# Score matmuls interleaved one by one, and the load for quantisation moved ahead in the DMA queue

### What is the reference?

```python
# L1 attention: x is the layer-normed h; the scale is one number for all 32 sequences
scale = jnp.maximum(jnp.max(jnp.abs(x)) / 127.0, 1e-08)
xq = jnp.clip(jnp.round(x / scale), -128.0, 127.0) * scale
Q, K, V = xq @ Wq + bq, xq @ Wk + bk, xq @ Wv + bv        # 12 heads of 16
z = einsum('bhnd,bhmd->bhnm', Q, K) * LOG2E
z = z - jnp.max(z, axis=-1, keepdims=True)
zi = jnp.floor(z); p = jnp.exp2(zi) * (1.0 + (z - zi))
ctx = (p / p.sum(-1, keepdims=True)) @ V
h = h + ctx @ Wo + bo
# L1 feed-forward
h = h + gelu(layernorm(h) @ in_weight.T + in_bias) @ out_weight
```

### What does the change do?

Three edits. In `load_quant`, the wait before batch b's load asks for all three signalled pieces of the quantisation of batch b-1 instead of the first. In SyncE's step, `load_quant(b + 4)` stands ahead of the load of `x_stack` and the store and load of the rows of maxima instead of behind them. In TensorE's step, the order of each four matmuls goes from scores, scores, shifted, shifted to shifted, scores, shifted, scores.

```diff
-                def load_quant(b, first=False):
-                    if not first:
-                        sp.wait_ge(xq_ready.sem, xq_ready.nth(b - 1, 1))
+                def load_quant(b):
+                    sp.wait_ge(xq_ready.sem, xq_ready.before(b))
                     sp.dma_start(h1[:], h3_dram[b]).then_inc(qx_landed.sem, 16)
...
                     if e is not None:
                         store_out(e)
+                    if n4:
+                        load_quant(b + 4)
                     if n2:
                         sp.wait_ge(parts_stored.sem, parts_stored.nth(b + 2))
                         sp.wait_ge(sT_psum.sem, sT_psum.nth(b, 24))
...
                     if nxt:
                         store_rows(b + 1, 0)
                         load_rows(b + 1, 1 - par_, 0, a_maxima)
-                    if n4:
-                        load_quant(b + 4)
                 for b in range(3):
-                    load_quant(b, b == 0)
+                    load_quant(b)
...
                         for k in range(4):
-                            if k % 2 == 0:
-                                if nxt:
-                                    scores(b + 1, 1 - par_, s, k)
-                                    scores(b + 1, 1 - par_, s, k + 1)
-                                if attn:
-                                    shifted_scores(b, par_, s, k, first)
-                                    shifted_scores(b, par_, s, k + 1, first)
+                            if attn:
+                                shifted_scores(b, par_, s, k, first)
+                            if nxt:
+                                scores(b + 1, 1 - par_, s, k)
```

### Where does the old version spend its time?

The page is one execution under the profiler, slowest core; times in us unless marked ns, Lnnn a source line. Parts: engine busy times, 40 slices in busy tenths (PEclk is TensorE's granted clock), DMA queues, the critical chain, the costliest instruction groups (busy, mean ns, idle before and its releaser), DMA issues. The chain is left out here.

```text
span 3485.8 us, 71261 instructions
## 1 busy us (share of the span) xinstructions
PE 3254.0 (93%) x21856; PEld 2187.1 (63%) x21856; DVE 2433.7 (70%) x6582; ACT 1782.4 (51%) x3404; POOL 535.8 (15%) x1081
## 2 busy tenths in 40 slices
PE   4999999999999999999999999399999999999998
PEld 2777777777777777777777777134454455455455
DVE  4666666666666666666666665478878878878874
ACT  3444444444543543543444442166766766666664
POOL 1001101101101101101100100222222222222220
PEclk7999999999999999999999999589999999999999
DMA  3000000000000000000000000222222222222220
GB/s 125 8 7 11 9 7 7 13 7 7 13 7 7 13 7 7 13 7 7 13 7 7 13 3 8 58 67 73 73 73 72 69 76 71 71 75 67 73 63 18
DMA packets 128554, 115.89 MB, mean 33 GB/s; under 512 B 14465, under 2 KB 114081, under 8 KB 128385
## 3 DMA queue, kind: packets, MB, share of 16 engines
q1 hardware_dynamic: 128512, 115.39, 11.8%
HBM read 67.26 MB, written 48.07 MB: 33 GB/s over the span
## 5 line engine op out<-in xcount | busy, mean ns | idle before, releaser
L1723 DVE TENSOR_REDUCE negmax<-ps 128x1 f32<-128x384 f32 x1152 | 584.4, 549 | 125.3 <-PE ps L1402 123.6
L634 PE MATMUL ps<-wdown,hid 128*128 128x192 f32 x3456 | 637.2, 327 | 0.0
L634 PEld LDWEIGHTS ps<-wdown,hid 128*128 128x128 f32 x3456 | 570.6, 190 | 24.9
L774 ACT ACTIVATE silu<-ps 128x384 f32<-128x384 f32 x576 | 283.0, 491 | 571.5 <-PE ps L279 563.7
L1036 DVE TENSOR_TENSOR gu<-ps,silu 128x384 f32<-128x384 f32 x576 | 317.3, 556 | 254.2 <-ACT silu L774 208.8
L279 PE MATMUL ps<-ffn_xa_hi,wa_hi 128*128 128x384 f16 x1344 | 440.9, 328 | 2.3 <-DVE ffn_xb L1775 1.5
L279 PE MATMUL ps<-ffn_xa_hi,wa_lo 128*128 128x384 f16 x1344 | 438.7, 326 | 0.0
L279 PE MATMUL ps<-ffn_xa_lo,wa_hi 128*128 128x384 f16 x1344 | 438.6, 326 | 0.0
L279 PE MATMUL ps<-ffn_xb,wb_lo 128*128 128x384 f16 x1344 | 438.6, 326 | 0.0
L279 PE MATMUL ps<-ffn_xb,wb_hi 128*128 128x384 f16 x1344 | 438.6, 326 | 0.0
L1044 DVE TENSOR_TENSOR hid<-gu,gates 128x384 f32<-128x384 f32 x576 | 311.4, 549 | 2.2 <-PE ps L634 1.3
(11 more groups left out here) (293 smaller groups left out, 5933.6 us busy)
## 6 DMA issues: line engine op xcount, KB each, us to landing
h<-h_scratch SPq DMA_DIRECT2D x64, 288.0 KB, 2.8
h_scratch<-h SPq DMA_DIRECT2D x32, 288.0 KB, 2.2
parts_scratch<-decay SPq DMA_DIRECT2D x96, 96.0 KB, 1.7
parts_scratch<-qk_min SPq DMA_DIRECT2D x192, 48.0 KB, 2.0
parts_scratch<-forget SPq DMA_DIRECT2D x96, 96.0 KB, 1.8
stacks<-parts_scratch SPq DMA_DIRECT2D x64, 144.0 KB, 3.3
gu<-parts_scratch SPq DMA_DIRECT2D x64, 144.0 KB, 3.4
out<-ho SPq DMA_DIRECT2D x32, 288.0 KB, 2.3
```

Of the source, the lines that this page charges most:

```text
L634: last = nc.tensor.matmul(D3[:, t, 0:D], hid[:, j % 3, cols(t)], wdown0[:, j, :], start=j == 0 and t != 1, stop=j == HT0 - 1, skip_group_c ...
L774: nc.scalar.activation(silu[:, i % 2, :], G[i % 2][:, 0:N], ACT.Silu).then_inc(silu_ready.sem, 1)
L1723: nc.vector.tensor_reduce(negmax[:, s % NT, h % 2, h // 2:h // 2 + 1], S[n % 2], AX.X, ALU.max, negate=True).then_inc(max_ready.sem, 1)
```

### How fast was the old version?

| | us |
|---|---|
| time, median of 3 runs | 3487.57 (3486.08 to 3490.13) |
| profiled execution, its own time | 3487.57 |
| profiled execution, span | 3485.8 |
| PE busy | 3254.0 (93%) |
| DVE busy | 2433.7 (70%) |
| ACT busy | 1782.4 (51%) |
| mean granted TensorE clock | 0.977 |

### Faster or slower?

Change in run time: +5.2%.

| | before | after |
|---|---|---|
| time, median (us) | 3488.85 (3486.08 to 3491.86) | 3671.18 (3669.8 to 3673.93) |
| span of the profiled execution (us) | 3485.8 | 3669.5 |
| PE busy (us) | 3254.0 | 3306.2 |
| mean granted TensorE clock | 0.977 | 0.953 |

The ratio of after to before is 1.0523, 95% interval 1.0505 to 1.0542: 182 us slower. The kernel before was timed again beside the changed one, hence the median 1.3 us above that of the first table.

What follows compares the result with a forecast made beforehand. TensorE was taken to set the pace of the second half. From 3487.6 us, 84 us of idle waits were added and 10 us for interleaving taken off: 3562 us, range 3525 to 3610.

Steps and rivals of the forecast that it cites:

- the late wait: SyncE's queue: stacks and rows of maxima wait behind load_quant for VectorE's third quantisation piece, landing 1.8 to 2.8 us late.
- The length of the wait: Start of each step on TensorE: 3.0 us idle, in the 28 steps that issue load_quant, +84 us.
- the rows' store: SyncE's queue: store starts near 2820.85, takes 1.35 us until reload; small transfers queue behind 864 KB, up to 2 us more.
- The stacks: SyncE's queue: last issue near 2820.4 lands 3.3 us later, at 2823.7, against a need at 2821.91.
- The interleaving of shifted and plain scores: TensorE's step: shifted scores start while plain scores wait for VectorE; credited 0.3 us per step, 10 us in all.
- The foretold escape: VectorE's third piece moves some 3 us ahead, loads land in time, about 3475 us; chance of faster by over 0.2% 0.06.

### Why the prediction had the direction and the late wait right, and the size wrong

The main cause: SyncE issues in order, and the change put a wait that ends late in a step, that of the load for quantisation for VectorE's third piece, in front of two loads that the next step's first matmuls need: the operands (`stacks`) and the rows of maxima. In 28 steps TensorE then stood still for 5.2 us and restarted at half its clock. The kernel took 3671.2 us, 182 us more than the 3488.9 of before, a ratio of 1.0523; foretold were 3562 us, 74 us more. It takes both of SyncE's edits. With the load for quantisation moved up but waiting for the first piece only, the kernel took 3481.5 us, with the late wait but the load in its old place 3482.4 us, against 3481.7 us with neither. All three contain the interleaving.

1. **The late wait.** Foretold: the stacks and the rows of maxima go out only once VectorE has ended the third piece of the quantisation, about 3.2 us ahead of the step's end, and come too late in 28 steps. That held: in the step read the piece ended at 2908.86, the first load went out at 2909.03, and TensorE was ready for the next step near 2912.2 and got its rows at 2917.78.

2. **The length of the wait: mis-sized.** Foretold 3.0 us per step, 84 us; measured 5.2 us, 146 us. The failing term is the rows' store. It was priced at the 1.35 us it took before, with up to 2 us allowed for queueing and little of that put into the sum. Behind the 864 KB issued just before it in the same queue it took 4.31 us in the step read and 3.6 to 4.4 us over all 28. With the rows sent ahead of the late wait, the store took 1.34 us again, TensorE waited 3.1 us for the stacks instead of 5.2 for the rows, and the kernel took 3604.4 us, 67 us less. That run took the rows out of the late wait as well as out of the queue. But with a store of 1.35 us behind the late wait the rows would have been some 2.6 us late (an estimate: in the step read they were 5.57 us late, and the store had grown by 2.96), sooner than the stacks. So the 67 us go to the queueing, with what the longer wait did to the clock. The stacks were mis-sized too, by less: 3.1 us late where 1.8 was foretold, with a median landing of 3.9 us in the changed kernel where 3.3 was taken. The Trainium skill, DMA: Bandwidth & Descriptors, section "Queues, rings and completion order", says that each DMA engine consumes descriptors in ring order and that the semaphore increment lands only after every earlier write from that engine. The trace agrees: 1.35 us with nothing before it, 4.31 us behind 864 KB. Whether that order holds the store up, or the bandwidth that it shares with the other transfers, no run here separates.

3. **The restart at half clock: left out altogether.** The sum charged idle time alone, with no reason given, as if the work behind it took as long as ever. Behind each wait TensorE restarted at the lower of its two clock levels (1.2 instead of 2.4 GHz): the first matmul took 0.49 to 0.50 us instead of 0.33, and in the step read the granted clock was 0.50 for about 5 us. A stretch of work that took 3.39 us before took 5.16 us. With TensorE kept busy through the wait by 30 matmuls on constants, the clock stayed up, that stretch took 3.39 us again, and the kernel took 3625.3 us although it did more: the half clock cost at least 46 us, 1.6 us per step. The added matmuls also stood ahead of one step that had nothing to wait for, where they cost about 5 us, so some 51 us, 1.8 us per step, is the better estimate; TensorE's busy time had grown by 52 us. The Trainium skill, TensorE: Matmul & The Clock Gate, section "Part 1: The HAM clock gate", says that the clock goes to 1.2 GHz when the engine has been idle and back to 2.4 GHz once it has been busy. The stretches read agree: 0.50 for 5 us behind 5.57 us of idling, then 1.00.

4. **The interleaving of shifted and plain scores.** Foretold a gain of 10 us; alone it gained 6 (3481.7 us against 3487.9). It nearly ended TensorE's waits for VectorE's maxima (26.0 us to 1.6), as foretold, but brought 22.1 us of waits for ScalarE's weights that were not foreseen. The credit was also read from too large a row: of its 36.4 us of idle time only 18.5 us were spent waiting for VectorE, and 13.8 us were a single wait for a load as the second half begins.

The profiles close the sum: the span grew by 183.7 us, in which TensorE was busy for 52.2 us more and idle for 131.5 us more. The idle time grew by less than the 146 us of new waits because other waits shrank: the interleaving accounts for some of it, and the wait for ScalarE's `qT` early in each step went from 13.1 us in all to 0.4. The foretold escape, that VectorE's third piece would move some 3 us earlier in its step, did not happen: it ended 3.4 us ahead of the end of TensorE's last matmul, against 3.3 us before. SyncE's two edits on the old order of matmuls were not tried together.

### What carries over to other kernels?

In a queue that issues in order, a wait delays everything behind it: before a transfer is moved up, compare the time when its wait ends with the time when the transfers behind it are needed. Price a small transfer by what is queued ahead of it when it is issued, not by its time in a quiet queue: here 3.6 to 4.4 us instead of 1.35. And a new wait on TensorE can cost more than its length, since the work behind it may run at the lower clock for a while: here some 1.8 us on top of 5.2.

### What was not expected of the hardware?

The clock fell after the shorter wait too: with the rows sent early, TensorE idled 2.96 us, and its granted clock was 0.85 in the next 1.8 us and 0.52 in the 3 us behind those, so the clock fell when TensorE was busy again. Behind the shortest of these waits, 2.34 us, it was 0.84 in the next 2 us and 0.54 in the 3 us behind those. In the changed kernel, with 5.57 us of idling, it was 0.50 from the first matmul on. And a store of 18 KB that takes 1.35 us by itself took 4.31 us behind 864 KB (3.6 to 4.4 us over the 28 steps), three times as long, though it shares no data with them.
